# Graph attention with residual and layer norm: adj times x as pairs of 64-row products

### What is the reference?

```python
Q = jnp.einsum('bnc,oc->bno', x, Wq) + bq
K = jnp.einsum('bnc,oc->bno', x, Wk) + bk
V = jnp.einsum('bnc,oc->bno', x, Wv)
score = jnp.einsum('bnc,bmc->bnm', Q, K)
score = jax.nn.softmax(score, axis=1)
score = jnp.einsum('bnm,mc->bnc', score, adj)
out = jnp.einsum('bnm,bmc->bnc', score, V)
x = _layernorm(x + out)
```

### What was edited?

In groups 2 to 7 each 128-row product is now two products of 64 rows, one on each row half of the array, and each half adds up in its own bank of `acc`. VectorE adds the two banks while it moves the group to `ax`: for these groups a reduction over pairs stands in place of the copy. As a group now holds both banks, it waits until the group before it has been moved; until now it waited for the one before that. Groups 0 and 1 stay as they are.

```diff
             def adj_times_x(group):
 
-                pe.wait_ge(ax_copied, group - 1)
-                into = acc[:, group % 2, :]
+                pe.wait_ge(ax_copied, group)
+
                 a, b = adj_high[:, group % ADJ_BUFS, :], adj_low[:, group % ADJ_BUFS, :]
+
+                def products(left, k, right, start=False, stop=False):
+                    for h in range(HALVES):
+                        last = nc.tensor.matmul(acc[:, h, :], left[rows(h), k * P:(k + 1) * P], right[rows(h), k, :],
+                                                start=start, stop=stop)
+                    return last
 
                 pe.wait_ge(adj_rounded, group - EARLY_ADJ + 1)
                 for k in range(NCH):
-                    ms = slice(k * P, (k + 1) * P)
-                    nc.tensor.matmul(into, a[:, ms], xn_high[:, k, :], start=(k == 0), stop=False)
-                    nc.tensor.matmul(into, a[:, ms], xn_low[:, k, :], start=False, stop=False)
+                    products(a, k, xn_high, start=(k == 0))
+                    products(a, k, xn_low)
                 pe.wait_ge(adj_split, group - EARLY_ADJ + 1)
                 for k in range(NCH):
-                    ms = slice(k * P, (k + 1) * P)
-                    last = nc.tensor.matmul(into, b[:, ms], xn_high[:, k, :], start=False, stop=(k == NCH - 1))
+                    last = products(b, k, xn_high, stop=(k == NCH - 1))
                 last.then_inc(ax_ready, 1)
...
             def copy_ax(group):
                 dve.wait_ge(ax_ready, group + 1)
-                nc.vector.tensor_copy(ax[:, group, :], acc[:, group % 2, :]).then_inc(ax_copied, 1)
+                if group < EARLY_ADJ:
+                    nc.vector.tensor_copy(ax[:, group, :], acc[:, group, :]).then_inc(ax_copied, 1)
+                else:
+                    nc.vector.tensor_reduce(ax[:, group, :], acc[:, :, :].rearrange("p h m -> p m h"), AX_X,
+                                            ALU.add).then_inc(ax_copied, 1)
```

### What does the profiler show before the change?

How to read it: one execution, slowest core, us unless ns; L and a number is a source line. 1 busy time by engine, 2 the same in 40 slices (tenths; PEclk the granted TensorE clock), 3 DMA queues, 4 the chain that set the end, 5 groups by cost and what they waited for, 6 DMA issues and landing times.

```text
span 180.6 us, 2804 instructions
## 1 busy us (share of the span) xinstructions
PE 173.5 (96%) x1044; PEld 102.3 (57%) x1044; DVE 126.2 (70%) x259; ACT 105.4 (58%) x176; POOL 54.2 (30%) x43
## 2 busy tenths in 40 slices
PE   7899999999999999999999999999999999999980
PEld 7587657787777764445446444543644544443750
DVE  1792527638273656869888888889888895994564
ACT  4670655456462709587586757858675665871130
POOL 1570852315050020020009006401800720458170
PEclk9999999999999999999999999999999999999998
DMA  5996477500024000600220350341024010010102
GB/s 188 349 405 249 108 221 194 177 0 0 4 60 116 0 0 4 153 23 0 61 59 0 118 114 4 104 98 30 0 91 89 0 64 0 0 58 0 62 19 99
DMA packets 7757, 14.99 MB, mean 83 GB/s; under 512 B 1088, under 2 KB 1472, under 8 KB 7744
## 3 DMA queue, kind: packets, MB, share of 16 engines
q1 hardware_dynamic: 7744, 14.82, 27.2%
HBM read 8.52 MB, written 2.10 MB: 59 GB/s over the span
## 4 chain that ended last, share of the span: by engine, by line
PE 76%; DVE 12%; DMA 4%; ACT 3%; SPq 2%; issue 1%; ACTq 0%; DVEq 0%
PE scores L301 22%; PE acc L365 22%; PE acc L347 6%; DVE neg_max L544 5%; PE acc L348 5%; PE acc L352 5%; PE acc L314 5%; PE scores L272 4%; PE acc L391 4%; DVE qk_low L534 3%; ACT probs L465 3%; DMA x_nodes<-xn 3%; DMA k_low<-qk_low 2%; PE acc L375 2%; PE scores L375 1%
## 5 line engine op out<-in xcount | busy, mean ns | idle before, releaser
L465 ACT ACTIVATE probs<-scores,neg_max 128x1024 f32<-128x1024 f32 x64 | 71.3, 1114 | 38.9 <-DVE neg_max L544 38.9
L544 DVE TENSOR_REDUCE neg_max<-scores 128x1 f32<-128x1024 f32 x64 | 75.2, 1218 | 16.9 <-PE scores L301 16.9
L365 PE MATMUL acc<-probs,ax_scaled 128*64 128x512 f32 x224 | 51.9, 598 | 0.0
L658 POOL TENSOR_TENSOR ax_scaled<-ax,recip 128x512 f32<-128x512 f32 x7 | 7.3, 1042 | 82.1 <-DVE recip L557 68.8
L301 PE MATMUL scores<-qk_high 64*128 64x512 f32 x64 | 30.0, 468 | 0.2
L301 PE MATMUL scores<-qk_high,k_high 64*128 64x512 f32 x64 | 29.9, 468 | 0.1
L365 PEld LDWEIGHTS acc<-probs,ax_scaled 128*64 128x64 f32 x224 | 14.7, 136 | 25.9 <-issue 25.5
L301 PE MATMUL scores<-qk_high,qk_low 64*128 64x512 f32 x64 | 25.0, 390 | 0.0
L301 PE MATMUL scores<-qk_high,k_low 64*128 64x512 f32 x64 | 25.0, 390 | 0.0
L301 PE MATMUL scores<-qk_low,qk_high 64*128 64x512 f32 x64 | 24.9, 389 | 0.0
L301 PE MATMUL scores<-qk_low,k_high 64*128 64x512 f32 x64 | 24.9, 389 | 0.0
(11 more groups left out here) (60 smaller groups left out, 230.8 us busy)
## 6 DMA issues: line engine op xcount, KB each, us to landing
adj_raw<-adjT SPq DMA_DIRECT2D x6, 512.0 KB, 4.6
x_nodes<-xn SPq DMA_DIRECT2D x8, 256.0 KB, 4.9
x_half<-xT SPq DMA_DIRECT2D x8, 256.0 KB, 2.9
k_high<-qk_high SPq DMA_DIRECT2D x16, 128.0 KB, 2.3
k_low<-qk_low SPq DMA_DIRECT2D x16, 128.0 KB, 2.3
out<-normed SPq DMA_DIRECT2D x7, 256.0 KB, 2.1
adj_raw<-adj_early SPq DMA_DIRECT2D x4, 256.0 KB, 4.5
out<-y SPq DMA_DIRECT2D x2, 128.0 KB, 1.7
```

Of the source, the lines that this page charges most:

```text
L365: last = nc.tensor.matmul(acc[rows(h), b % 2, :], ax_scaled[:, b % 2, j, :], probs[:, b % 2, j, h * BANK:(h + 1) * BANK], start=(j == 0), ...
L465: nc.scalar.activation(probs[:, par, j, :], buffer_of(j)[:, :, :].rearrange("p h m -> p (h m)"), ACT.Exp, bias=neg_max[:, par, j:j + 1], a ...
L544: nc.vector.tensor_reduce(neg_max[:, batch % 2, j:j + 1], buffer_of(j)[:, :, :].rearrange("p h m -> p (h m)"), AX_X, ALU.max, negate=True) ...
L658: nc.gpsimd.tensor_tensor(ax_scaled[:, b % 2, :, :], ax[:, :, b * C:(b + 1) * C], recip[:, b % 2, :].unsqueeze(2).broadcast_to([P, NCH, C] ...
```

### How long did it take before?

| | |
|---|---|
| time, median of 3 runs | 182.65 us (182.13 to 183.76) |
| the profiled execution: its time, its span | 182.62 us, 180.6 us |
| busy: TensorE, VectorE, ScalarE, GpSimd | 96%, 70%, 58%, 30% of the span |
| chain that ended last, by engine | TensorE 76%, VectorE 12%, DMA 4%, ScalarE 3% |
| chain, lines of groups 2 to 7 (L347, L348, L352) | 6%, 5%, 5% of the span |
| L540 `copy_ax`, 8 times | 690 ns each |
| L544 maximum of a score tile, 64 times | 1218 ns each |
| L658 `divide_ax`, 7 times | 1042 ns each |
| granted clock of TensorE, mean | 0.997 |

### Faster or slower?

New time over old: 0.9881, so faster.

The changed kernel takes 180.7 us (median of 4 runs, 180.5 to 180.93) against 182.81 us before (median of 4 runs); the ratio is 0.9881 with an interval of 0.9834 to 0.9929. A second comparison on the chip gave 180.47 against 182.7 us, 0.9878 with an interval of 0.9854 to 0.9902. So the kernel became about 1.2% faster, 2.1 to 2.2 us. The forecast of 181.0 us, range 180.2 to 182.6 us, held.

The account below looks back on a forecast made before the run. The prediction took TensorE to set the pace where the change acts. Its terms, -2.2 us for passages and +0.6 us given back after group 7, summed to -1.6 us, for 181.0 us, range 180.2 to 182.6 us.

Parts of the forecast that it names:

- Pairs cost no more than what they replace: TensorE, adj groups: a pair of 64-row products every 0.23 us against 0.226 us for a 128-row product.
- Both passages should vanish, 5 x 0.44 = 2.2 us: TensorE, groups 3 to 7: switches from 64 rows to 128 and back disappear, saving 0.44 us per group.
- The new wait between groups costs nothing: Between groups: the reduction ends in about 1.7 us, within the 2.1 us of the following score burst.
- A reduction of 1.16 us or a little more: VectorE: reduction over 1024 elements replaces the 0.69 us copy, taking some 0.5 us longer.
- the strongest way to a slower kernel: VectorE reduction takes about 2.4 us; groups 4 to 7 and aggregation wait; 184.8 us; slower by over 1% given 0.08.
- 0.4 to 0.6 us given back after group 7: After group 7: the longer reduction is on the path before division and first aggregation, losing 0.4 to 0.6 us.
- Group 2 waits for transfers afterwards: After group 2: a wait for transfers follows, so only groups 3 to 7 count towards the 2.2 us saving.

### Why was the prediction right?

The forecast of a gain of 1.65 us and the mechanism behind it held. The main cause: TensorE loses 0.21 us each time that it passes between products of 64 rows and products of 128 rows, and the change removed two such passages from each of five groups. With a single 128-row product put back among the 24 pairs of each of these groups the whole gain was gone (182.73 us against 180.47 us for the changed kernel and 182.86 us before), with seven in a row it was 183.29 us, and with two apart, so four passages, 184.56 us.

- "Pairs cost no more than what they replace": right. The prediction read it from the score products of the kernel before, which already ran as pairs (one every 0.23 us). In the changed kernel a pair takes 0.227 us, the 128-row product took 0.226 us.
- "Both passages should vanish, 5 x 0.44 = 2.2 us": right in kind, a little small. The cycle of a three-score burst and a group fell from 7.95 to 7.48 us, 0.47 us, so five are worth 2.35 us. Two passages measure 0.42 to 0.43 us; the last 0.04 us is not shown to belong to them.
- "The new wait between groups costs nothing": right for the groups behind a burst, and overlooked ahead of group 2. A group now waits until the one before has been moved out of both banks, and the burst between them covers that. With reductions after groups 2 to 6, or with the shorter copy of one bank there (which leaves out half of the sum), the stretch from the start of group 2 to the projection after the first aggregation (the products that form the queries and keys of a later batch) was 47.44 and 47.43 us. But group 2 follows group 1 with only one projection between, and now waits for the copy of group 1: its second step came 1.57 us after the start of that projection, where it was 1.45 us before, in spite of a saved passage. Against the 1.20 us at the next projection of the kernel before, where neither a passage nor a wait follows, the wait takes by estimate 0.37 us; it stands in all seven traces of the changed kernel and its variants, and as no run leaves it out, how much of it reaches the end of the kernel is open.
- "A reduction of 1.16 us or a little more": it took 1.225 us; the strongest way to a slower kernel, that its inner pairs lie a bank apart and it takes double, did not come. The Trainium skill, page "VectorE: DVE Perf Modes", section "The perf-mode tier table (the rule you actually need)", has `tensor_reduce` at its base rate whatever its type and place. The trace agrees as far as it goes: 1225 ns for 1024 elements in pairs a bank apart, 1218 ns for the maximum of 1024 elements in a row.
- "0.4 to 0.6 us given back after group 7": right, and at the lower end. TensorE waited 0.40 us for the division before the first aggregation. With the copy of 0.69 us after group 7 alone, which leaves out the second bank, the kernel took 180.0 us, 0.47 us less than the unaltered one beside it. The prediction's sum took the upper end, 0.6 us.
- "The reduction takes double, 184.8 us" (the way to a slower kernel): the sum is off as it stands, since 182.65 - 2.2 + 4 x 0.6 + 1.6 gives 184.45 us; nothing in the forecast hangs on it.
- "Group 2 waits for transfers afterwards": not so in the execution profiled after. In that of before the first score product waited for the transfer of `k_low` (the low parts of the keys), which landed at 25.69 us; after, the chain runs through group 2 and the projection without a transfer. From the start of the projection to the second pair of scores it took 26.07 - 24.55 = 1.52 us before and 25.91 - 24.82 = 1.09 us after, 0.43 us less. At the next projection, where no transfer is waited for, the same stretch took 50.11 - 48.91 = 1.20 us before and 48.57 - 47.48 = 1.09 us after. So 0.11 us belongs to the passage out of group 2, which the prediction did not count; the other 0.32 us is the wait for the transfer, and whether that went with the change or with that one execution is open.

Put together: from the start of group 2 to the projection after the first aggregation, 69.18 - 18.91 = 50.27 us became 67.13 - 19.24 = 47.89 us. The 2.38 us are 2.35 (five cycles) + 0.43 (after group 2) - 0.40 (the wait). Group 2 itself began 0.33 us later in the execution profiled after: 0.24 us had passed before the projection ahead of it began (18.01 against 17.77 us), ahead of anything that the change touches, and 0.09 us came between that projection and group 2, where the new wait stands. So 2.05 us reach the later projection, and the span is 2.1 us shorter: what comes behind moved as a whole, as forecast. The two terms that were mis-sized (2.2 for 2.35 us, 0.6 for 0.40 us) both hid a part of the gain, and neither the 0.43 us after group 2 nor the wait ahead of it was in the sum; that these two pull in opposite ways is luck. The forecast of 1.65 us was thus half a microsecond too cautious, and its largest chance, 0.52, lay on a change within 1%, where 1.2% was measured.

### What carries over to other kernels?

Where products of two row shapes alternate on TensorE, count the passages and not the products: here each cost 0.21 us, as much as one more product, and a single product of the other shape in a group cost 0.43 us. A product of 128 rows ran here as a pair of 64 rows into two banks at the same rate (0.227 against 0.226 us). The price is paid by the engine that adds the banks up; look for the place where it is on the path (here after the last group, 0.40 to 0.47 us), and for what must now wait for both banks (here group 2, about 0.37 us). The sign of a passage in these traces is a weight load that starts together with its product and with idle time before it, where the others run one product ahead.

### What did the runs show of the hardware that was not expected?

The cost sits in both steps of a passage: after the change of shape the first product starts about 0.1 us late, and the second is another 0.1 us late behind it (0.32 and 0.34 us for steps of 0.227 us). A change of bank and of tile at the same place cost nothing (steps of 0.22 and 0.23 us). Whether both halves of a pair could add up in one bank, which would spare the reduction, was not tried. The moment at which group 2 begins varied between 18.70 and 20.09 us over the profiled executions of the changed kernel and its variants, which have the same work before it; differences of a few tenths of a microsecond are better read from a stretch than from one span.
